# Decoder block: series steps, row transposes and rotary keys re-ordered between attention and feed-forward

**Profiler page.** How to read it: one execution, slowest core, us unless ns; L and a number is a source line. 1 busy time by engine, 2 the same in 40 slices (tenths; PEclk the granted TensorE clock), 3 DMA queues, 4 the chain that set the end, 5 groups by cost and what they waited for, 6 DMA issues and landing times.

```text
span 1039.6 us, 11960 instructions
## 1 busy us (share of the span) xinstructions
PE 861.2 (83%) x4156; PEld 600.3 (58%) x4156; DVE 777.1 (75%) x1026; ACT 424.0 (41%) x1135; POOL 318.6 (31%) x194
## 2 busy tenths in 40 slices
PE   2368876899977869799966869999887798998898
PEld 1254345465665647365655657565765585666786
DVE  3799997898879995898979896789679943342432
ACT  3656673355723224356713224345323222442221
POOL 4033330123342572132342572223244720011122
PEclk9679855899997899899987899999979989999899
DMA  9036921111102323311103223411013232210241
GB/s 278 25 152 236 371 111 31 61 62 51 41 1 78 97 74 132 91 61 51 41 1 96 78 74 112 122 61 62 0 51 109 90 112 90 83 44 18 82 146 62
DMA packets 43995, 91.99 MB, mean 88 GB/s; under 512 B 8032, under 2 KB 19552, under 8 KB 43328
## 3 DMA queue, kind: packets, MB, share of 16 engines
q1 hardware_dynamic: 43936, 91.23, 27.1%
HBM read 76.02 MB, written 15.20 MB: 88 GB/s over the span
## 4 chain that ended last, share of the span: by engine, by line
PE 39%; DVE 14%; issue 3%; ACT 2%; POOL 2%; DVEq 0%; POOLq 0%; ACTq 0%
PE bank L1327 15%; PE bank L1459 8%; PE bank L1585 5%; DVE h L1086 3%; PE bank L1508 3%; PE bank L1472 2%; PE bank L1497 2%; DVE v L1075 1%; PE bank L1525 1%; DVE da L1080 1%; PE bank L1564 1%; DVE region L1169 1%; POOL y L533 1%; DVE v L1082 1%; ACT region L593 1%
## 5 line engine op out<-in xcount | busy, mean ns | idle before, releaser
L1327 PE MATMUL bank<-x_hi,w_hl 128*128 128x512 f32 x752 | 270.7, 423 | 23.6 <-DVE region L1170 12.1
L533 POOL TENSOR_TENSOR y<-y,h 128x1024 f32<-128x1024 f32 x62 | 153.3, 2473 | 200.6 <-DVE h L1086 199.9
L1327 PEld LDWEIGHTS bank<-x_hi,w_hl 128*128 128x128 f32 x752 | 147.0, 196 | 64.6 <-issue 34.0
L1327 PE MATMUL bank<-x_lo,w_hl 128*128 128x512 f32 x376 | 151.6, 403 | 0.0
L1086 DVE TENSOR_TENSOR_SCAN h<-da,v 128x1024 f32<-128x1024 f32 x64 | 146.7, 2292 | 2.2
L593 ACT ACTIVATE region<-bank 128x512 f32<-128x512 f32 x116 | 69.0, 597 | 187.1 <-PE bank L1459 127.1
L546 POOL TENSOR_TENSOR region<-region 128x512 f32<-128x512 f32 x52 | 86.9, 1672 | 181.5 <-ACT region L593 148.6
L1142 DVE TENSOR_TENSOR region<-bank,rope_q 128x1024 f32<-128x1024 f32 x96 | 115.8, 1222 | 27.3 <-PE bank L1327 24.1
L1459 PE MATMUL bank<-region,n_mat 128*64 128x512 f32 x512 | 121.0, 616 | 15.2 <-DVE x L1256 10.2
L733 ACT ACTIVATE region<-bank 128x512 f32<-128x512 f32 x52 | 31.0, 597 | 174.6 <-PE bank L1327 161.4
L1585 PE MATMUL bank<-w,region 128*128 128x256 f32 x416 | 101.4, 392 | 0.0
(11 more groups left out here) (182 smaller groups left out, 1264.3 us busy)
## 6 DMA issues: line engine op xcount, KB each, us to landing
w_hl<-w_split SPq DMA_DIRECT2D x52, 512.0 KB, 4.0
w_hl<-w_split SPq DMA_DIRECT2D x32, 768.0 KB, 4.3
w<-in_w SPq DMA_DIRECT2D x52, 128.0 KB, 2.5
w_split<-w_hl SPq DMA_DIRECT2D x8, 768.0 KB, 3.2
x<-in_w SPq DMA_DIRECT2D x13, 256.0 KB, 10.3
x_raw<-in_x SPq DMA_DIRECT2D x4, 512.0 KB, 5.1
region<-in_wq SPq DMA_DIRECT2D x1, 2048.0 KB, 11.7
w_split<-x_hi SPq DMA_DIRECT2D x4, 512.0 KB, 4.8
```

Of the source, the lines that this page charges most:

```text
L533: nc.gpsimd.tensor_tensor(y[:, :, :], y[:, :, :], h[:, n % SLOTS], ALU.add).then_inc(s["y_add"], 1)
L1327: last = mm(b, l, r, start=i_ == 0, stop=i_ == len(pairs) - 1)
```

**Old kernel.**

- median of 3 runs: 1043.83 us (1041.95 to 1043.98)
- the profiled execution: 1041.65 us, span 1039.6 us
- TensorE matmul busy: 861.2 us (83%)
- TensorE weight load busy: 600.3 us (58%)
- VectorE busy: 777.1 us (75%)
- ScalarE busy: 424.0 us (41%)
- GpSimd busy: 318.6 us (31%)
- mean granted TensorE clock: 0.904 of full

**Task.**

```python
def reference(x, ctx_512, ...):
    x = x + _L0_attn_ref(_layernorm(x), ...)              # state-space layer
    x = x + _L0_xattn_ref(_layernorm(x), ctx_512, ...)    # cross-attention
    x = x + _L0_ffn_ref(_layernorm(x), ...)               # experts
    return x

# state-space layer (16 states per channel)
xc = silu(causal_conv(x))
proj = xc @ x_proj_w.T
dt = softplus(dt_raw @ dt_proj_w.T + dt_proj_b)
log_dA = maximum(dt[..., None] * -exp(A_log), LOG_EPS)
h = scan of exp(log_dA) and dt * B * xc along time
y = einsum('bts,btds->btd', C_ssm, h) + D_param * xc

# cross-attention
q_big = rope(einsum('bshk,hkq->bshq', q_hk, w_kc_q))
kv_r = rope(kv_c)                                         # the keys
scores = einsum('bhsr,bhlr->bhsl', q_r, k_r); attn = softmax(scores)
ctx = ... attn, kv_r, w_kc_kv ...;  return ctx @ Wo.T

# experts
scores = sigmoid(xt @ gate_w.T); top 2, normalised, times 2.5
y = silu(xt @ w1) * (xt @ w3) @ w2, weighted per token, plus the shared expert
```

**Change tried.** The rotary keys are cut into two functions: turn_keys (three products) runs on GpSimd after the softmax weights of pair 3, add_keys (two sums into bd) after the product of tile 2. The y addition that belongs to tile 0 comes ahead of the power of the third layer norm. The series has its first step between the layer norms of the two halves and the other two where all three stood; their waits stand ahead of the steps and not behind them. The x3_lo of the first half stands ahead of the second half's residual addition and no longer inside its layer norm. On TensorE the row transposes of the second half move ahead of the last of the three early up products.

```diff
@@ -29,6 +29,7 @@
 UNITS = [1, 1, 1, 0, 1, 1, 1, 1, 1, 1, 0, 1, 1, 0, 1, 1, 0, 1, 1, 1, 0, 0, 0, 0]
 PRE, PRE_TOO, PAIR0, LN_SLOT, TILE0 = 0, 1, 2, HP + 2, HP + 3
 TAIL_C, TAIL_LN = 9, 10
+KEYS_AT = (3, 2)
 
 FRONT = [[], ["conv"], ["silu"], ["split"], ["third_part"], [], [], []]
 C_AT = HP - 1
...
@@ -501,10 +502,9 @@
 
             kv = Steps(pool, s, "kv", KV_N)
 
-            def rope_keys(g):
+            def turn_keys(g):
                 kv.start(g)
                 pool.wait_ge(*s.at("ld_c", (g + 1) * 32))
-                pool.wait_ge(*s.at("pe_ctx", g * HP))
                 cos = rope_k[:, 0:1, :].to_broadcast([P, NB, DC])
                 for lo in (0, DC // 2):
                     hi = DC // 2 - lo
...
@@ -513,6 +513,9 @@
                         rope_k[:, 1:2, lo:lo + DC // 2].to_broadcast([P, NB, DC // 2]), ALU.mult))
                 pool.wait_ge(*kv.at(2))
                 kv.link(nc.gpsimd.tensor_tensor(kr[:, :, :], kr[:, :, :], cos, ALU.mult))
+
+            def add_keys(g):
+                pool.wait_ge(*s.at("pe_ctx", g * HP))
                 for rows, cols in ((slice(0, SEQ), slice(0, DC)), (slice(SEQ, P), slice(DC, P))):
                     kv.link(nc.gpsimd.tensor_tensor(bd[rows, :, cols], kr[rows], kr_t[rows], ALU.add))
 
...
@@ -566,21 +570,25 @@
                     for n in states(PAIR0 + p, ahead):
                         unit(g + 1, n)
                     norm(g, p)
+                    if ahead and p == KEYS_AT[0]:
+                        turn_keys(g + 1)
+                for n in states(TILE0, ahead):
+                    unit(g + 1, n)
                 rstd(2, g)
                 for n in states(LN_SLOT, ahead):
                     unit(g + 1, n)
-                if ahead:
-                    rope_keys(g + 1)
                 for m in range(MT):
                     if ahead and m == TAIL_LN:
                         rstd(1, g + 1)
-                    for n in states(TILE0 + m, ahead):
+                    for n in states(TILE0 + m, ahead and m > 0):
                         unit(g + 1, n)
                     if ahead and m == TAIL_C:
                         pool.wait_ge(*s.at("unit", (g + 2) * NS * UNIT_N))
                         add_y(g + 1, NS - 2)
                         add_y(g + 1, NS - 1)
                     ffn_tile(g, m)
+                    if ahead and m == KEYS_AT[1]:
+                        add_keys(g + 1)
 
             for g in range(NG):
                 body(g, g + 1 < NG, g + 2 < NG)
...
@@ -952,8 +960,6 @@
                     step.mark(V.bn_aggr(mv[:, t, :], st[:, t, :]))
                 dve.wait_ge(*step.at(2 * len(tiles) + 1))
                 step.mark(V.tensor_scalar(w[:, 0, ts], mv[:, ts, 1], EPS, None, ALU.add))
-                if meanwhile:
-                    meanwhile()
                 dve.wait_ge(*s.at(LN_SEM[k][1], n + 1))
 
                 step.link(V.tensor_tensor(w[:, 2, ts], w[:, 1, ts], w[:, 1, ts], ALU.mult))
...
@@ -1030,18 +1036,21 @@
                 front_w(g)
                 front_log(g)
 
-            def front_series(g):
+            def front_series(g, part_):
 
                 e, series = sp_e[:, :, :], u[g % 2][:, :, :]
-                dve.wait_ge(*s.at("act_q", g + 1))
-                soft.link(V.tensor_tensor(series, series, e, ALU.mult))
-                for k in (-1 / 2, 1.0):
-                    soft.link(V.scalar_tensor_tensor(out=series, in0=series, scalar=k, in1=e, op0=ALU.add,
-                                                     op1=ALU.mult))
+                dve.wait_ge(*soft.at(soft.k))
+                if part_ == 0:
+                    dve.wait_ge(*s.at("act_q", g + 1))
+                    soft.mark(V.tensor_tensor(series, series, e, ALU.mult))
+                else:
+                    soft.mark(V.scalar_tensor_tensor(out=series, in0=series, scalar=(-1 / 2, 1.0)[part_ - 1], in1=e,
+                                                     op0=ALU.add, op1=ALU.mult))
 
             def front_masks(g):
 
                 e, c, series = sp_e[:, :, :], log_at(g), u[g % 2][:, :, :]
+                dve.wait_ge(*soft.at(SP_MASK - 2))
                 soft.mark(V.scalar_tensor_tensor(out=series, in0=e, scalar=SMALL, in1=series, op0=ALU.is_lt,
                                                  op1=ALU.mult))
                 dve.wait_ge(*soft.at(SP_MASK - 2))
...
@@ -1279,16 +1290,21 @@
                         unit(g + 1, n)
                 dve.wait_ge(*s.at("out_done", g * 16))
                 for j in range(2):
+                    if j:
+                        if further:
+                            front_series(g + 2, 0)
+                        x3_lo(g, 0)
                     dve.wait_ge(*s.at("pe_wo", 2 * g + j + 1))
                     V.tensor_tensor(x2[:, 2 * j:2 * j + 2, :], x1[:, 2 * j:2 * j + 2, :],
                                     q_ps[j][:, :].rearrange("p (t d) -> p t d", t=2),
                                     ALU.add).then_inc(s["x2_ready"], 1)
                     dve.wait_ge(*s.at("x2_ready", g * 4 + j + 1))
-                    layernorm(2, g, x2, j, (lambda: x3_lo(g, 0)) if j else None)
+                    layernorm(2, g, x2, j)
                 for n in states(LN_SLOT, ahead):
                     unit(g + 1, n)
                 if further:
-                    front_series(g + 2)
+                    front_series(g + 2, 1)
+                    front_series(g + 2, 2)
                 x3_lo(g, 1)
                 if further:
                     front_masks(g + 2)
...
@@ -1753,8 +1769,9 @@
                 logits(g, 0)
                 first = ((0, 0), (0, 1), (1, 0))
                 for m, w in first:
+                    if (m, w) == first[-1]:
+                        x3_rows(g, 1)
                     half_up(g, m, w, 0)
-                x3_rows(g, 1)
                 logits(g, 1)
                 for m, w in first:
                     half_up(g, m, w, 1)
```

More of the change, by code:

```diff
@@ L550, in _ @@
             pool.wait_ge(*s.at("ld_const", 80))
-            rope_keys(0)
+            turn_keys(0)
+            add_keys(0)
             for n in range(NS):
@@ L937, in _, with layernorm @@
             ln = [Steps(dve, s, LN_SEM[k][0], ln_out(k)) for k in range(3)]
-            def layernorm(k, g, x, part_=0, meanwhile=None):
+            def layernorm(k, g, x, part_=0):
                 st, mv, w = ln_stats[k], ln_mv[k], ln_s[k]
@@ L964, in layernorm, with front_ln @@
                                                  op0=ALU.mult, op1=ALU.mult))
-            def front_ln(g, meanwhile=None):
+            def front_ln(g):
                 dve.wait_ge(*s.at(f"ld_x_{g % 2}", (g // 2 + 1) * 16))
-                layernorm(0, g, x_raws[g % 2], meanwhile=meanwhile)
+                layernorm(0, g, x_raws[g % 2])
             conv = Steps(dve, s, "conv", CONV_N)
@@ L1226, in _ @@
             front_w(0)
-            front_series(0)
+            for part_ in range(3):
+                front_series(0, part_)
             front_log(0)
@@ L1244, in _ @@
             tail_rest(0)
-            front_series(1)
+            for part_ in range(3):
+                front_series(1, part_)
             front_masks(1)
```

**Predicted.** One serial chain from projection through layer norm, x3_lo, logits and routing was taken to bound the stretch before the gated tiles. Gains of 18 us less 6 us of hindrance, net 12, gave 1031.5 us, range 1024 to 1039.

**After the run.** The kernel now needs 0.75% less time.

The changed kernel takes 1034.6 us (median of 4 runs, 1033.03 to 1038.09) against 1042.9 us for the kernel before on the same chip (median of 4 runs, 1041.95 to 1043.98): 8.3 us less, a ratio of 0.9925 with a 95% interval from 0.9896 to 0.9953. The profiled execution took 1038.09 us, the longest of the four.

A forecast was written before the change was run, and what follows sets the result against it.

The forecast's parts named there:

- The bound: Between attention and feed-forward tiles: one serial chain binds; TensorE's waits before the logits sum to 25.5 us over four groups.
- The gain: Attention-to-tiles stretch: about 6.8 us each in groups 0 and 1, 2.2 each in 2 and 3; 18 us in all.
- Its reason: Series steps between layer norm and x3_lo: slowed by GpSimd's key and y additions; three cost 7.76 us, undisturbed 2 x 1.23.
- The step that failed: Keys beside VectorE work in pair 3 and tile 2: hindrance 2 us each of three times, 6 us in all.
- The other side: Keys beside pair 3 and tile 2 delay tile products 6 us per group, ending at 1046 us; slower 0.05.

**Why the prediction was right in direction and 3 us too low.**

The changed kernel was forecast at 1031.5 us and took 1034.6, 8.3 us less than before. The main cause of the 8.3 us: the stretch from the residual addition to tile 0 became 18.6 us shorter over four groups (110.60 to 92.02 us), and the key additions, now after tile 2, cost 10.3 us on VectorE in the state unit (two products, two clamps and a scan) that follows tile 3 (21.87 to 32.19 us over three groups). 18.6 less 10.3 is 8.3.

- **The bound.** The forecast called the stretch one serial chain, in which TensorE waits for x3_lo. Right for groups 0 and 1: the wait, summed over all groups, fell from 25.5 to 3.6 us, and tile 0 began 6.4 and 7.1 us earlier where the second half's x3_lo began 6.4 and 6.9 us earlier. In groups 2 and 3 this x3_lo came 3.4 and 3.7 us earlier and tile 0 only 2.2 and 2.9. TensorE's clock accounts for that in group 2: before, its first 12 logits matmuls took 2.72 us at a granted clock of 0.50 of full (1.2 GHz) and the second 12 took 1.50 us at 1.00 (2.4 GHz); after the change it was the other way round. The forecast had no clock in it, and in this group the clock gave early what it took back later.
- **The gain.** Forecast 6.8 us in each of groups 0 and 1 and 2.2 us in each of groups 2 and 3, 18 us in all; the trace has 6.4, 7.1, 2.2 and 2.9, that is 18.6 us. With GpSimd's program as before and the rest of the change the stretch gains 8.4 us, and with GpSimd's part alone 9.2 us, of which 1.4 came in group 3, where that part alters nothing: both halves of the change are needed for the whole. In all four groups the first logits began 2.1 us earlier (in group 0, 9.09 and then 6.98 us after the residual addition), since the first half's x3_lo no longer stood inside the second half's layer norm; that is nearly the whole gain forecast for groups 2 and 3.
- **Its reason.** The series steps were read as slow because GpSimd works beside them. That holds: two steps took 2.48 us with GpSimd silent and 4.52 us with the keys put back beside them. Of the transposes' move little is to be seen. In groups 1 and 3 TensorE idled 1.74 us before them, with only two up products ahead, and the third product took 0.95 us, so that it would have fitted in. In groups 0 and 2 it idled 0.88 and 0.84 us and the third took 1.63 us; I estimate from these that the move saved at most 0.8 us in each. Its share was not measured by itself.
- **The step that failed** is the size of the price of the moved keys: "I estimate that hindrance at 2 us each time, 6 us in all", for the keys beside pair 3 and tile 2 together, a figure for which the forecast named no row. It measured 10.3 us. Pair 3 cost nothing that shows (first pair to residual addition 361.34 and 361.58 us), since the turning ran where VectorE waited or read a PSUM bank (in group 0 from 244.4 to 247.2 us, where VectorE waited until 245.3 and its product with a PSUM operand took 1.21 us, as elsewhere). Tile 2 cost 3.4 to 3.5 us in each of three groups, because the additions also displaced the y addition from such products onto two clamps (0.74 to 1.01 and 0.68 to 2.85 us) and the scan (2.29 to 3.26 us). I had counted the moved work and not what it pushes on. (18 less 6 also gives 1031.8 us from the 1043.83 of the median before, and not the 1031.5 that I wrote.)
- **The proof of that price.** With the key additions moved on to tile 11 alone, where no state unit runs, the clamp took 0.68 us and the scan 2.29 us again, and the kernel ran at 0.9834 of before (0.978 to 0.9888) against 0.9925 (0.9896 to 0.9953) for the change: about 9 us more, as the 10.3 us would have it. These runs were made on another chip, so the ratios are held against each other.
- **The other side**, the strongest case against the forecast, had the keys beside pair 3 and tile 2 delay the tiles by 6 us per group and eat the whole gain. One of its two places was right, tile 2, and the loss was put too high: 3.4 to 3.5 us per group were lost.

The slowdowns look like those of whole instructions that shut each other out. In the change, the long clamp began at 341.49 us and ended at 344.34, 0.54 us after the y addition of GpSimd ended (343.80), and it takes 0.68 us undisturbed; the scan ended at 347.64, 2.15 us after GpSimd's next product (345.49), which is nearly its whole undisturbed time (2.29 us). The products that read one operand from PSUM stayed at 1.21 us beside the key additions. The Trainium skill, page "SBUF — State Buffer", section "Who interferes with whom", says that a VectorE instruction with two SBUF inputs contends with a GpSimd instruction that reads SBUF, that one in a two-port mode contends with GpSimd too and the later of the two fully blocks, and that one with at most one SBUF input outside those modes does not contend. The trace agrees for the scan (two SBUF inputs) and for the products, with the numbers just given; that the clamps, with one SBUF input, run in a two-port mode is not shown by it.

**What to carry to other kernels.**

When work is moved on GpSimd, look at what VectorE does at that moment and at what GpSimd does next: the piece that is pushed back may be the one that pays. In this kernel GpSimd's work was free beside VectorE instructions that read a PSUM operand (1.21 us each) and where VectorE waits, and it cost time beside clamps, scans and series steps, whose operands all lie in SBUF; look for such places first. Such a loss stands in the durations of instructions (2.85 us for a clamp that takes 0.68) and in no list of waits, so compare the median and the longest duration of a line before looking for idle time.

**What was not expected of the hardware.**

The layer norm's steps on 128x2 elements, which take 0.16 us, took 0.65 to 1.10 us beside GpSimd's key work: so here even a tiny instruction was held up for most of a microsecond. And the time before the first pair, in which all these kernels do the same work, changed by up to 6 us between profiled executions (first softmax maximum at 199.64 us before, 203.14 in the change, 205.48 with GpSimd's part alone, 201.24 with the additions at tile 11), nearly as much as the effect itself. Only stretches that repeat from trace to trace could be read to a microsecond, such as tile 3 to tile 4, which took 21.87 us in each of the three kernels without the key additions at tile 2, and 32.19 and 32.08 us in the two with them.
